# Two phases of a layer reordered: normalising, transposing and top-2 routing of token batches, and the tile loop of attention, with one GpSimd wait kept in the first batch

## The chip, the core and the metric

One core of one Trainium2 chip. The metric is the device time of one execution in microseconds. Five engines run their own instruction streams in program order and meet through semaphores: TensorE (PE, with its weight loads PEld), VectorE (DVE), ScalarE (ACT), GpSimd (POOL) and SyncE (SP), which issues most transfers.

## The reference, cut to what matters

```python
x = L0_attn_hidden_states                      # (4, 1024, 256)
xn = _layernorm(x, axis=-1)
x = x + attention(xn) + ffn(xn)

# ffn: top-2 of 8 experts, plus a shared expert
scores = softmax(xf @ gate_weight.T)
topk_w, topk_idx = top_k(scores, 2)            # normalised to sum 1
g = silu(x @ w_gate[e].T) * (x @ w_up[e].T)
y = sum_e cw[t, e] * (g @ w_down[e].T) + swiglu(x, sw_gate, sw_up, sw_down)

# attention, 16 heads of 16, elu(.) + 1 on q and k
a_f = einsum('bhsd,mhde->mbhse', sq, fine_memories)     # 4 memories, each over its norm
out_fine = sum_m softmax(mean norm)_m * a_f / n_f
out_coarse = (sq @ sum_m M_m) / (sq @ sum_m z_m)
p = sigmoid(relu(coarse @ eg_w1.T + b1) @ eg_w2.T + b2)
memory = p * out_fine + (1 - p) * out_coarse
local = causal linear attention of q, k, v in chunks
out = (gate * memory + (1 - gate) * local) @ w_o.T
```

## The kernel before, in words

Three phases follow each other. **Tokens** (`tokens_phase`) goes over 4 batches of 1024 tokens, which the program numbers b = 2 to 5, each in two halves s of 512 tokens. ScalarE normalises eight tiles of 128 rows (`normed`, L441) with a scale and a shift per row that GpSimd works out from VectorE's statistics (`scale_and_shift`, L782 to L785). TensorE transposes the rows (L311), ScalarE copies the result as the high part of a split (`xT[0]`, L459), VectorE makes the low part (`xT[1]`, L656). `hidden(k)`, k = 0 to 5, makes the gate and up products of the shared expert in the order of `STEPS`; the steps 0 and 1 also hold the router's logits. ScalarE does `silu_of(k)` (L468) and `high(k)` (L478), VectorE `rows_of(k)` (gate times up, L664) and `low(k)` (L671). `down(0)` and `down(1)` (TensorE, L87 to L89) are the down projections of the halves, `residual(0)` and `residual(1)` (VectorE, L680) add the input and free the banks; `down(1)` uses the banks of `down(0)`. Between them VectorE picks the two experts of each token (L707 to L725), TensorE counts (`ranks`), VectorE turns the counts into row numbers (L733 to L747, `s_slot`), and GpSimd stores each normalised row at its two places in `d_rows` (L802, sixteen indirect stores of 128 rows a batch). In batches 2 and 3 GpSimd waits after every two stores until they have landed. Its next `scale_and_shift` stands behind them in its queue. The rows of odd and even batches lie in two buffers `xn`, so that a batch may be normalised only when the stores of two batches before have landed. The weights of the experts are split on ScalarE (L502) and VectorE (L751) in the same loop.

**Experts** (`experts_phase`) runs over 72 blocks of 128 rows and is not changed.

**Attention** (`attention_phase`) goes over 32 tiles of 128 tokens, 8 a batch, b = 1 to 4 here. One list, `attention_order`, names the items of all tiles; every engine walks the same list and does its part of each item, so that the list is the program order of all four engines. In tile i (batch b, tile t): `scores` (TensorE L1369; VectorE masks them into `probs`, L1617), `coarseT` (transposes `coarse`, L1386, copied by ScalarE, L1505), `keys`, `hidden` (L1391; ScalarE L1509), `state` 0 and 1 (L1438) with VectorE's `fold` (L1647), `oproj` of tile i-2 (TensorE L1381; VectorE adds it to `total`, L1663), `norms` of tile i+1 (L1350; ScalarE copies to `with_mem`, L1484; VectorE L1605 to L1610 gives `coarse`), `values` (L1403; ScalarE L1512), `gate` (L1431; ScalarE L1516), `local` (L1414 and L1424; VectorE L1623 to L1626), `rest` (VectorE L1631 to L1643), the two halves of `fine` of tile i-1 (VectorE L1655, then GpSimd sums them to `att`, L1702 to L1706), and `outT` of tile i-1 (TensorE L1377, ScalarE L1493). With `outT` ScalarE scales the two rows that the experts gave each token (L1500), GpSimd adds them and adds them to `total` (L1692, L1693, `s_ysum`) and issues the gather of three tiles later (L1675, L1678). Projections of the next batch (`xT`, `q`, `k`, `v`, `mask`) are spread over tiles 3 to 7 and 0 as `fill`; tiles 1 to 3 carry the least.

TensorE's results go to a ring of seven banks in the order of `RING`; each use waits until the bank's use seven places before has been read. `oproj` is read by VectorE only when the row sum is there:

```python
elif what == "oproj":
    since(dve, ready["oproj"], b * NT + t + 1)
    since(dve, s_ysum, b * NT + t + 1)
    dve.tensor_tensor(total[:, t, :], ps[:, 0:H], total[:, t, :], ALU.add).then_inc(s_sum, 1)
```

## Time and profile before

| | |
|---|---|
| three runs, us | 765.44, 771.53 (median), 1183.32 |
| profiled execution, us | 766.17 |
| its span, us; mean granted TensorE clock | 764.3; 0.958 of full speed |
| phases in the span | tokens to about 186, experts to about 359, attention to the end |
| TensorE busy (weight loads beside it) | 650.9 us, 85% (539.2) |
| VectorE, ScalarE, GpSimd busy | 507.0 (66%), 358.4 (47%), 325.7 (43%) |
| chain that ended last | TensorE 27%, VectorE 12%, issue 6%, GpSimd 4%, ScalarE 3% of the span |

Busy shares are means over phases with different limits. TensorE counts as busy from the start of a matrix product to its modelled end, so a wait shows only where nothing is in flight. The bracket behind a row of the timeline is the time that the engine stood before it and what ended it.

### The profile page before, as it was taken

Reading aid. Unit: us, or ns where it says so; the run is one execution under the profiler, and the core shown is the slowest. Engines: PE = TensorE matmul, PEld = TensorE weight load, DVE = VectorE, ACT = ScalarE, POOL = GpSimd, SP = SyncE. Lnnn points to the kernel's source line nnn. Section 1 sums busy time; section 2 is a strip of 40 time slices with the busy share of each in tenths; the row PEclk is TensorE's granted clock in tenths of the full one; section 3 lists DMA queues with packets and bytes.
Section 4 is the critical chain, followed back from the end, with each engine's and each line's share of the span. In section 5 each row is a group of like instructions: output and inputs, shape, how many; then the busy total and the mean of one; then the engine's idle time right before and its main releaser. Section 6 shows DMA issues by size and latency. Waiting matters only on the chain.

```text
span 764.3 us, 23126 instructions
## 1 busy us (share of the span) xinstructions
PE 650.9 (85%) x8226; PEld 539.2 (71%) x8226; DVE 507.0 (66%) x1362; ACT 358.4 (47%) x902; POOL 325.7 (43%) x406
## 2 busy tenths in 40 slices
PE   1979796985999999997788988889888999898882
PEld 1777775774999999996566766667666767666661
DVE  3757574476566666666577777777767676867772
ACT  4535352543344444444544645555546455454441
POOL 1143525755810000001245564666554646556763
PEclk9999999898999999998899999999989999999996
DMA  8117263624533333333300112201122102011110
GB/s 268 53 76 246 78 231 135 228 96 159 163 114 123 112 121 116 123 114 118 122 17 18 55 57 72 78 24 40 61 84 68 34 16 85 18 55 59 32 42 28
DMA packets 60109, 71.42 MB, mean 93 GB/s; under 512 B 7596, under 2 KB 55052, under 8 KB 60012
## 3 DMA queue, kind: packets, MB, share of 16 engines
q1 hardware_dynamic: 50940, 52.61, 21.2%
q0 software_dynamic: 6656, 16.86, 6.7%
q8 instruction: 69, 1.13, 0.6%
q10 hardware_dynamic: 2416, 0.59, 0.4%
q14 instruction: 28, 0.23, 0.1%
HBM read 38.45 MB, written 31.59 MB: 92 GB/s over the span
## 4 chain that ended last, share of the span: by engine, by line
PE 27%; DVE 12%; issue 6%; POOL 4%; ACT 3%; DVEq 0%; POOLq 0%; ACTq 0%
PE a_ring L1424 3%; PE a_ring L1350 3%; PE a_ring L87 3%; PE a_sums L1438 3%; DVE probs L1617 3%; PE a_ring L88 2%; PE a_ring L89 2%; PE a_ring L1381 2%; PE a_ring L1403 2%; PE a_ring L1414 2%; PE a_ring L1391 1%; DVE rest L1639 1%; DVE mem_rows L1626 1%; ACT with_mem L1484 1%; DVE state L1647 1%
## 5 line engine op out<-in xcount | busy, mean ns | idle before, releaser
L1484 ACT ACTIVATE with_mem<-a_ring 128x340 f32<-128x340 f32 x128 | 47.7, 460 | 77.6 <-PE a_ring L1350 77.6
L1692 POOL TENSOR_TENSOR yg<-yg 128x256 f32<-128x256 f32 x32 | 24.9, 777 | 125.1 <-ACT yg L1500 125.1
L1678 POOL DMA_INDIRECT yg<-d_grouped_y,from_row x64 | 71.6, 1119 | 15.5 <-issue 11.5
L1675 POOL TENSOR_TENSOR tick_a<-lane 128x1 f32<-128x1 f32 x32 | 9.5, 298 | 147.6 <-POOLq L815 145.3
L87 PE MATMUL e_up<-wb,xb 128*128 x144 | 53.0, 368 | 0.5 <-issue 0.5
L959 ACT ACTIVATE hb<-e_h 88x256 fp32r<-88x256 f32 x72 | 27.4, 381 | 52.1 <-PE e_h L934 52.1
L1702 POOL TENSOR_TENSOR mem_rows<-mem_rows 128x512 f32<-128x512 f32 x32 | 41.1, 1286 | 22.1 <-DVE mem_rows L1655 21.6
L1438 PE MATMUL a_sums<-v,k_tok 64*128 64x136 f32 x240 | 43.8, 302 | 7.2 <-DVE state L1647 7.2
L87 PE MATMUL e_y<-wd,hb 88*128 x146 | 48.6, 333 | 1.0 <-DVE hb L998 1.0
L991 DVE TENSOR_TENSOR h_sb<-e_up,silu 128x176 f32<-128x176 f32 x72 | 24.6, 341 | 35.5 <-ACT silu L954 35.5
L1617 DVE TENSOR_TENSOR probs<-a_ring,causal 128x256 f32<-128x256 f32 x128 | 47.3, 408 | 0.0
L88 PE MATMUL e_up<-wb,xb 128*128 x144 | 46.9, 326 | 0.0
L89 PE MATMUL e_up<-wb,xb 128*128 x144 | 46.9, 326 | 0.0
L802 POOL DMA_INDIRECT d_rows<-v,slot_i x32 | 32.4, 1012 | 30.3 <-DMA d_rows<-v,slot_i 22.7
L1655 DVE TENSOR_TENSOR mem_rows<-with_mem,coef 128x512 f32<-128x512 f32 x64 | 45.0, 705 | 0.0
L802 POOL DMA_INDIRECT d_rows<-sqT,slot_i x32 | 32.6, 1018 | 26.2 <-DMA d_rows<-sqT,slot_i 18.6
L87 PE MATMUL t_y<-shared_w,hT 128*128 128x256 f32 (+1 forms) x96 | 29.2, 304 | 15.8 <-DVE xn_in L680 10.8
L954 ACT ACTIVATE silu<-e_up 128x176 f32<-128x176 f32 x72 | 22.9, 318 | 41.3 <-PE e_up L89 41.3
L1438 PEld LDWEIGHTS a_sums<-v,k_tok 64*128 64x128 f32 x240 | 32.0, 187 | 13.5 <-issue 13.5
L88 PE MATMUL e_y<-wd,hb 88*128 x146 | 41.4, 284 | 0.0
L89 PE MATMUL e_y<-wd,hb 88*128 x146 | 41.4, 283 | 0.0
L998 DVE TENSOR_TENSOR hb<-e_h,hb 88x256 fp32r<-88x256 f32 x72 | 30.3, 421 | 14.7 <-ACT hb L959 12.5
(295 smaller groups left out, 2077.1 us busy)
## 6 DMA issues: line engine op xcount, KB each, us to landing
xg<-d_rows SPq DMA_DIRECT2D x77, 128.0 KB, 2.0
d_grouped_y<-y_sb SPq DMA_DIRECT2D x73, 128.0 KB, 1.8
d_base<-xn_in SPq DMA_DIRECT2D x8, 512.0 KB, 3.1
xn_in<-d_xn SPq DMA_DIRECT2D x4, 1024.0 KB, 5.6
total<-d_base SPq DMA_DIRECT2D x8, 512.0 KB, 5.1
out<-total SPq DMA_DIRECT2D x8, 512.0 KB, 4.0
mem_rows<-in_w_up SPq DMA_DIRECT2D x4, 704.0 KB
v<-in_x_tok SPq DMA_DIRECT2D x2, 1024.0 KB, 8.2
```

What stands on the lines that cost most here:

```text
L87: pe.matmul(out, a[0], b[0], start=start, stop=False)
L88: pe.matmul(out, a[0], b[1], start=False, stop=False)
L89: return pe.matmul(out, a[1], b[0], start=False, stop=stop)
L802: pool.indirect_dma_start(d["rows"], bass.IndirectOffsetOnAxis(ap=slot_i[u][:, k, t:t + 1], axis=0), xn[u][:, t, :], None).then_inc(s_sc[u ...
L959: act.activation(hb[o][0][:, :, :], ps_h[o][0:FC, 0:2 * P].rearrange("p (k n) -> p k n", k=2), ACT.Copy).then_inc(s_hh, 1)
L998: dve.tensor_tensor(hb[o][1][:, :, :], ps_h[o][0:FC, 0:2 * P].rearrange("p (k n) -> p k n", k=2), hb[o][0][:, :, :].bitcast(F32), ALU.subt ...
L1438: mm = pe.matmul(ps[:, m * HH * HE:(m + 1) * HH * HE], k_tok[of, m * P:(m + 1) * P], v1[of, t, m * HH:(m + 1) * HH, 0:HE], start=(t == 0 a ...
L1484: act.activation(with_mem[t % 2][:, j:NP:PP, :], ps[:, 0:KC * WN].rearrange("p (m w) -> p m w", m=KC), ACT.Copy).then_inc(s_with, 1)
L1617: dve.tensor_tensor(probs[:, j, :, :], ps[:, 0:4 * CH].rearrange("p (h i) -> p h i", i=CH), c["causal"][:, 0:CH].unsqueeze(1).broadcast_to ...
L1655: dve.tensor_tensor(prod[:, half, :, :].rearrange("p g n (r e) -> p g (n r) e", e=HD), with_mem[t % 2][:, half, 0:CF].rearrange("p g (m e) ...
L1678: pool.indirect_dma_start(yg[tile % GATHERS][:, k, :], None, d["grouped_y"], bass.IndirectOffsetOnAxis(ap=c["from"][:, k, tile:tile + 1], ...
L1702: link(pool.tensor_tensor(part[:, :, :, :], prod[:, :, 0:2, :], prod[:, :, 2:4, :], ALU.add))
```

## The change

No product is added or removed.

In the tokens, the first half of the next batch is normalised on ScalarE behind `silu_of(4)`, transposed on TensorE between `hidden(5)` and `down(1)`, and copied on ScalarE and VectorE behind `high(5)` and `low(5)`; its second half follows. On VectorE `rows_of(3)` stands among the picks, `rows_of(4)` behind the row numbers, `residual(0)` ahead of `rows_of(5)`; on ScalarE `high(3)` stands ahead of the weights. On GpSimd the scale and shift of batch b+2 follow the stores of batch b, and only batch 2 still waits for the landing of every two stores.

In attention, an item `rows` is split from `outT` (the scaling on ScalarE and the row sum on GpSimd) and stands at the tile's end; `outT` of tile i-2 follows the scores of tile i; all four scores come together; `rest` of tile i-1 follows them; `oproj` comes ahead of `state` 0, `hidden` behind it; both halves of `fine` follow `fold` 0; `fold` 1 comes ahead of `local`. `with_mem` and `state` get a third buffer. The gather of tile i+1 is issued behind `att` of tile i-1. The diff, cut:

```diff
...
-                    for s in range(NS):
+                    def rows_T(b, s):
...
+                                                  xn[b % 2][:, s * TS + j, kc * P:(kc + 1) * P],
...
+                    if b == 2:
+                        rows_T(2, 0)
+                    rows_T(b, 1)
...
                     hidden(5)
                     if b == B + 1:
                         early_rows()
+                    else:
+                        rows_T(b + 1, 0)
                     down(1)
...
-                    for s in range(NS):
-                        if b == 2 and s:
-                            normed(2, 0, range(TS, NT))
+                    def xT_high(b, s):
...
+                    if b == 2:
+                        xT_high(2, 0)
+                        normed(2, 0, range(TS, NT))
+                    xT_high(b, 1)
...
                     high(2)
+                    high(3)
...
                         act.activation(w[part][0][:, bass.ds((b - 2) * size, size)], st, ACT.Copy).then_inc(s_wh, 1)
                     silu_of(4)
-                    high(3)
+                    if b <= B:
+                        act.wait_ge(s_rstd, b + 2)
+                        act.wait_ge(s_xst[1 - u], (it + 1 + u) * 16)
+                        if b > 2:
+                            act.wait_ge(s_sc[1 - u], (it + u) * SCATTERED)
+                        else:
+                            act.wait_ge(s_swl, len(shared))
+                        normed(b + 1, 1 - u, range(TS))
                     high(4)
                     silu_of(5)
                     high(5)
                     if b <= B:
-                        act.wait_ge(s_rstd, b + 2)
-                        act.wait_ge(s_xst[1 - u], (it + 1 + u) * 16)
-                        if it + u:
-                            act.wait_ge(s_sc[1 - u], (it + u) * SCATTERED)
-                        else:
-                            act.wait_ge(s_swl, len(shared))
-                        normed(b + 1, 1 - u, range(NT))
+                        xT_high(b + 1, 0)
+                        normed(b + 1, 1 - u, range(TS, NT))
...
-                    for s in range(NS):
+                    def xT_low(b, s):
...
+                    if b == 2:
+                        xT_low(2, 0)
+                    xT_low(b, 1)
...
                     link(dve.tensor_reduce(r_m[:, 2, :], r_b[:, :, :], AX.X, ALU.max))
+                    rows_of(3)
                     link(dve.tensor_tensor(r_c[:, :, :], r_b[:, :, :], over_experts(r_m[:, 2, :]),
                                            ALU.is_equal))
...
                     dve.tensor_tensor(mask[:, 0:NT, :], picks[0], picks[1],
                                       ALU.add).then_inc(s_mask, 1)
-                    rows_of(3)
                     low(2)
-                    rows_of(4)
                     low(3)
...
                     dve.tensor_copy(slot_i[u][:, :, :], slot_f[:, :, :]).then_inc(s_slot, 1)
+                    rows_of(4)
                     for n, (part, st, size) in enumerate(pieces):
...
                     low(4)
+                    residual(0)
                     rows_of(5)
                     low(5)
-                    residual(0)
+                    if b <= B:
+                        xT_low(b + 1, 0)
...
-                    if b <= B:
-                        scale_and_shift(b + 1)
+                    if b == 2:
+                        scale_and_shift(3)
...
-                            if b < B and k:
-                                pool.wait_ge(s_sc[u], it * SCATTERED + 16 * TOP * (t + 1))
+                            if b == 2 and k:
+                                pool.wait_ge(s_sc[u], 16 * TOP * (t + 1))
+                    if b < B:
+                        scale_and_shift(b + 2)
...
         more = fill + [None] * 5
-        order += [("scores", b, t, j) for j in range(2)]
+        order += [("scores", b, t, j) for j in range(4)]
+        if i > 1:
+            order.append(("outT", *tiles[i - 2], 0))
         if i:
-            order.append(("fine", *tiles[i - 1], 0))
-        order += [("scores", b, t, j) for j in range(2, 4)] + [("coarseT", b, t, 0)]
+            order.append(("rest", *tiles[i - 1], 0))
+        order.append(("coarseT", b, t, 0))
         if not i:
             order += [("q", 1, 1, 0), ("q", 1, 1, 1)]
-        if i:
-            order.append(("fine", *tiles[i - 1], 1))
         if t == 0:
             order.append(("mean", b, 0, 0))
-        order += [("keys", b, t, 0), more[0], ("hidden", b, t, 0), ("state", b, t, 0), ("fold", b, t, 0)]
+        order += [("keys", b, t, 0), more[0]]
         if i > 1:
             order.append(("oproj", *tiles[i - 2], 0))
+        order += [("state", b, t, 0), ("hidden", b, t, 0), ("fold", b, t, 0)]
+        if i:
+            order += [("fine", *tiles[i - 1], j) for j in range(KC)]
         if i + 1 < len(tiles):
             order += [("norms", *tiles[i + 1], j) for j in range(NB3)]
         if t == 0:
...
             order.append(("state", b, t, 1))
         if t == 0:
             order.append(("weights", b, 0, 0))
-        order += [("local", b, t, 0), ("rest", b, t, 0)]
         if t < NT - 1:
             order.append(("fold", b, t, 1))
+        order.append(("local", b, t, 0))
         order += more[3:5]
         if i:
-            order.append(("outT", *tiles[i - 1], 0))
-    order += [("fine", B, NT - 1, 0), ("fine", B, NT - 1, 1), ("oproj", B, NT - 2, 0), ("outT", B, NT - 1, 0),
-              ("oproj", B, NT - 1, 0)]
+            order.append(("rows", *tiles[i - 1], 0))
+    order += [("outT", B, NT - 2, 0), ("rest", B, NT - 1, 0), ("fine", B, NT - 1, 0), ("fine", B, NT - 1, 1),
+              ("oproj", B, NT - 2, 0), ("rows", B, NT - 1, 0), ("outT", B, NT - 1, 0), ("oproj", B, NT - 1, 0)]
     return [x for x in order if x]
...
-        with_mem = [sb(f"with_mem{q}", [P, NP, WN]) for q in range(2)]
+        with_mem = [sb(f"with_mem{q}", [P, NP, WN]) for q in range(3)]
...
-        state = [sb(f"state{h}", [P, KC, HH * HE]) for h in range(2)]
+        state = [sb(f"state{h}", [P, KC, HH * HE]) for h in range(3)]
...
-                                               sqT[:, m, t * P + h * CH:t * P + (h + 1) * CH], state[h][:, m, :],
+                                               sqT[:, m, t * P + h * CH:t * P + (h + 1) * CH],
+                                               state[(2 * t + h) % 3][:, m, :],
...
+                    if what == "rows":
+                        tile = (b - 1) * NT + t
+                        rows = yg[tile % GATHERS]
+                        act.wait_ge(s_ga[tile % GATHERS], 16 * TOP * (tile // GATHERS + 1))
+                        for k in range(TOP):
+                            ins = act.activation(rows[:, k, :], rows[:, k, :], ACT.Copy,
+                                                 scale=c["cw"][:, k, tile:tile + 1])
+                        ins.then_inc(s_yc, 1)
...
-                        since(act, s_prod, b * KC * NT + KC * (t - 1))
-                        act.activation(with_mem[t % 2][:, j:NP:PP, :],
+                        since(act, s_prod, b * KC * NT + KC * (t - 2))
+                        act.activation(with_mem[((b - 1) * NT + t) % 3][:, j:NP:PP, :],
...
-                        tile = (b - 1) * NT + t
-                        rows = yg[tile % GATHERS]
-                        act.wait_ge(s_ga[tile % GATHERS], 16 * TOP * (tile // GATHERS + 1))
-                        for k in range(TOP):
-                            ins = act.activation(rows[:, k, :], rows[:, k, :], ACT.Copy,
-                                                 scale=c["cw"][:, k, tile:tile + 1])
-                        ins.then_inc(s_yc, 1)
...
                     elif what == "fold":
                         since(dve, ready["state"], b * STATES + 2 * t + j + 1)
-                        since(dve, ready["local"], b * NT + t + j)
-                        dve.tensor_tensor(state[1 - j][:, :, :].rearrange("p k (h e) -> p k h e", e=HE),
+                        since(dve, ready["local"], b * NT + t)
+                        dve.tensor_tensor(state[(2 * t + j + 1) % 3][:, :, :].rearrange("p k (h e) -> p k h e", e=HE),
...
-                    if what == "outT":
+                    if what == "rows":
...
                         pool.tensor_tensor(total[:, t, :], total[:, t, :], rows[:, 0, :],
                                            ALU.add).then_inc(s_ysum, 1)
-                        if tile + GATHERS < B * NT:
-                            since(pool, s_ysum, b * NT + t + 1)
-                            fetch(tile + GATHERS)
...
                         pool.tensor_tensor(att[:, :], att[:, :], rest[:, :], ALU.add).then_inc(s_att, 1)
+                        tile = (b - 1) * NT + t
+                        if tile and tile - 1 + GATHERS < B * NT:
+                            since(pool, s_ysum, b * NT + t)
+                            fetch(tile - 1 + GATHERS)
...
```

## Rows read from the trace of the kernel before

**Rows 1.** TensorE's timeline, attention, batch 2, tiles 1 to 3 (start, us, engine, line)
```profile
479.89 0.91 PE L1369 MATMUL a_ring<-sqT,masked 32*64 32x64 f32 x64
...
489.99 0.91 PE L1369 MATMUL a_ring<-sqT,masked 32*64 32x64 f32 x64
...
491.84 0.62 PE L1391 MATMUL a_ring<-coarseT,w 128*64 128x128 f32 x4 [0.35 <-ACT coarseT L1505]
...
493.02 0.70 PE L1438 MATMUL a_sums<-v,k_tok 64*128 64x136 f32 x4 [0.56 <-DVE state L1647]
...
495.05 0.86 PE L1350 MATMUL a_ring<-memory_or_stage,sqT 32*128 32x170 f32 x16 [0.27 <-DVE probs L1617]
...
500.99 0.91 PE L1369 MATMUL a_ring<-sqT,masked 32*64 32x64 f32 x64
...
512.04 0.90 PE L1369 MATMUL a_ring<-sqT,masked 32*64 32x64 f32 x64
```

**Rows 2.** timeline of GpSimd in tile 2 of that batch
```profile
491.42 0.82 POOL L1692 TENSOR_TENSOR yg<-yg 128x256 f32<-128x256 f32 x1 [2.15 <-ACT yg L1500]
...
493.52 1.46 POOL L1678 DMA_INDIRECT yg<-d_grouped_y,from_row  x1
...
496.25 1.29 POOL L1702 TENSOR_TENSOR mem_rows<-mem_rows 128x512 f32<-128x512 f32 x1
...
498.44 0.92 POOL L1706 TENSOR_TENSOR att<-att,rest 128x256 f32<-128x256 f32 x1
```

**Rows 3.** timeline of VectorE in tile 2 of that batch
```profile
491.69 0.83 DVE L1643 TENSOR_TENSOR rest<-mem_rows,rest 128x256 f32<-128x256 f32 x1
...
492.45 0.42 DVE L1647 TENSOR_TENSOR state<-a_sums,same_head 128x272 f32<-128x272 f32 x1
...
495.68 0.41 DVE L1663 TENSOR_TENSOR total<-a_ring,total 128x256 f32<-128x256 f32 x1
```

**Rows 4.** timeline of TensorE, longer tiles of batch 2, one of batch 4
```profile
514.22 0.44 PE L1386 MATMUL a_ring<-ident,coarse 128*128 128x128 f32 x2 [1.27 <-DVE a_xT L1552]
...
540.41 0.65 PE L1391 MATMUL a_ring<-coarseT,w 128*64 128x128 f32 x4 [1.13 <-DVE probs L1617]
...
551.91 0.65 PE L1391 MATMUL a_ring<-coarseT,w 128*64 128x128 f32 x4 [1.33 <-DVE probs L1617]
...
728.21 0.41 PE L1377 MATMUL a_ring<-ident,att 128*128 128x128 f32 x2 [0.49 <-POOL att L1706]
```

**Rows 5.** timeline of TensorE, tokens, batches 3 to 5
```profile
77.13 0.38 PE L87 MATMUL t_y<-shared_w,hT 128*128 128x256 f32 x1 [1.23 <-DVE hT L671]
...
87.35 0.36 PE L87 MATMUL t_y<-shared_w,hT 128*128 128x256 f32 x1 [2.92 <-DVE xn_in L680]
...
93.24 1.04 PE L311 MATMUL t_a<-ident,sqT 128*128 128x128 f32 x8
...
96.26 0.48 PE L87 MATMUL t_g<-xT,shared_w 128*104 128x512 f32 x1
...
133.68 1.97 PE L311 MATMUL t_a<-ident,v 128*128 128x128 f32 x8 [4.63 <-ACT v L441]
```

**Rows 6.** timeline of GpSimd, tokens
```profile
82.50 0.69 POOL L782 TENSOR_TENSOR varp<-meanvar,ln_eps 128x8 f32<-128x8 f32 x1 [1.49 <-DMA d_rows<-sqT,slot_i]
...
85.30 0.20 POOL L785 TENSOR_TENSOR shift<-shift,rstd 128x8 f32<-128x8 f32 x1
...
151.48 0.99 POOL L802 DMA_INDIRECT d_rows<-sqT,slot_i  x1 [0.30 <-issue]
```

**Rows 7.** timeline of ScalarE, tokens, before batch 5
```profile
131.56 4.04 ACT L441 ACTIVATE v<-v,shift,rstd 128x256 f32<-128x256 f32 x8 [8.51 <-POOL shift L785]
```

**Rows 8.** two lines of VectorE: count, ns min/median/max, first and last start, forms
```profile
L1643 DVE TENSOR_TENSOR rest<-mem_rows,rest x32: 424/832/922, 384.5 to 746.8; 128x256 f32<-128x256 f32 x32
...
L1655 DVE TENSOR_TENSOR mem_rows<-with_mem,coef x64: 672/674/1211, 385.8 to 748.3; 128x512 f32<-128x512 f32 x64
```

**Rows 9.** windows: length, busy us of the five engines, clock, DMA share, GB/s
```profile
130.00:140.00 10.00, 5.02 (x20) 4.25 (x21) 2.43 (x4) 6.20 (x12) 7.59 (x11) 0.66 0.86 268
```

More of the change, by code:

```diff
@@ L1131 @@
 GATHERS = 3
-NO_BANK = ("weights", "mexp", "mask", "fine", "rest", "fold", "state")
+NO_BANK = ("weights", "mexp", "mask", "fine", "rest", "rows", "fold", "state")
 RING = [x for x in ATT_ORDER if x[0] not in NO_BANK]
@@ L1460, in walk @@
                     if what not in ("xT", "q", "k", "v", "keys", "outT", "coarseT", "hidden", "values", "gate",
-                                    "mexp", "norms"):
+                                    "mexp", "norms", "rows"):
                         continue
@@ L1544, in walk @@
                     bb, t = b, n
-                    if what in ("mexp", "v", "coarseT", "keys", "hidden", "outT", "values", "gate", "mask"):
+                    if what in ("mexp", "v", "coarseT", "keys", "hidden", "outT", "values", "gate", "mask", "rows"):
                         continue
@@ L1603, in walk @@
                         since(dve, s_with, b * NB3 * NT + NB3 * (t + 1))
-                        both = with_mem[t % 2]
+                        both = with_mem[((b - 1) * NT + t) % 3]
                         link(dve.tensor_scalar(rn[:, :, :, :].rearrange("p g n r -> p g (n r)"),
@@ L1655, in walk @@
                         dve.tensor_tensor(prod[:, half, :, :].rearrange("p g n (r e) -> p g (n r) e", e=HD),
-                                          with_mem[t % 2][:, half, 0:CF].rearrange("p g (m e) -> p g m e", e=HD),
+                                          with_mem[((b - 1) * NT + t) % 3][:, half, 0:CF].rearrange("p g (m e) -> p g m e", e=HD),
                                           coef[:, half, :, :].rearrange("p g n r -> p g (n r)").unsqueeze(3)
```

2 lines of the change are left out of this document (1 added, 1 removed).

## The prediction

> **What bounds the kernel now.** I read the page first (TensorE is busy 85% of the span, no other engine over 66%), then the timeline of TensorE in each of the three phases with the idle time ahead of each group, then VectorE, ScalarE and GpSimd over the same stretches. The experts' phase has no gap on TensorE and the change does not touch it, so two phases remain. Tile t is 128 tokens, batch b is 1024; the token phase counts its batches 2 to 5.
>
> In the attention phase, tiles 1, 2 and 3 of the second batch start at 479.89, 489.99, 500.99, and the next at 512.04: they take 10.10, 11.00 and 11.05 us [rows 1]. The reader is to see in the middle one that TensorE waits three times, 0.35 for ScalarE's copy of `coarseT`, 0.56 for VectorE's `fold` and 0.27 for VectorE's last `probs`: 1.18 us, so TensorE's own work is 9.8. GpSimd in the same tile runs without a break from 491.42 to 499.36 (498.44 + 0.92): two row adds, two gather issues, three adds for `att`, 7.94 us [rows 2]. It is hidden, since nothing that VectorE or TensorE does early in the next tile waits for its end. In longer tiles, which carry projections of the next batch, TensorE waits 1.27, 1.13 and 1.33 us once each, always for VectorE, whose `rest` stands ahead of the work that TensorE needs; the last tiles have little TensorE work and already wait for GpSimd's `att` (0.49) [rows 4].
>
> In the token phase TensorE waits 1.23 us before `down(0)` and 2.92 before `down(1)`, and needs 3.02 (93.24 to 96.26) to transpose the next batch, because its second half waits for the first half's copies [rows 5]. At the last boundary there is a larger wait: ScalarE stands 8.51 us until GpSimd has the scale and shift of batch 5 [rows 7], and TensorE stands 4.63 [rows 5].
>
> **Attention, step by step.** The instructions are the same; their order changes. VectorE does all four `probs` right behind `local`, `rest` of the tile before goes behind them, `fold` 1 ahead of `local`; TensorE does `hidden` behind `oproj` and `state` 0. So each of the three releasers above is moved ahead of its waiter, and I cost those waits at zero. What is late next: VectorE's `oproj` of tile i-2 now stands ahead of `fold` 0 and both `fine` of tile i-1, and it waits for GpSimd's row sum of i-2, which GpSimd does behind `att` of i-2 and the gather issue. That closes a loop once a tile: GpSimd 7.94 [rows 2], then VectorE's `oproj` 0.41, `fold` 0.42 [rows 3] and two `fine` of 0.67 [rows 8], 2.17, less some 0.2 since neighbours overlap (in rows 3 `state` starts at 492.45, before 491.69 + 0.83 = 492.52), and 0.1 for the hand-over: 10.0 us. TensorE's 9.8 in the middle tile is below that, so the short tiles go at 10.0. Tiles 1 to 3 then gain 32.15 - 30.0 = 2.15 in each of three batches, 6.4. The last batch's short tiles I leave at nothing: GpSimd sets their pace before and after. Each longer tile carries one to four projections beside the middle tile's kind of work, so TensorE needs over 10 us there, the loop has slack, and the waits of 1.27, 1.13 and 1.33 go: 3.73 three times, 11.2. Sum 17.6.
>
> Left at nothing: the third buffers of `with_mem` and `state` (no instruction); ScalarE's two row copies at the tile's end (ScalarE is 47% busy; if they came late, GpSimd's row add would wait for them, each us straight in the loop); the gather issued behind `att`, one tile less ahead (two tiles, 20 us, stay as cover; if it landed later, ScalarE's queue would stand). In the kernel's tail, `fine` of tile 6 falls some 2 us later and the row add no longer stands between `att` and the last sum, about 2 earlier.
>
> That VectorE and GpSimd disturb each other is in the rows: `rest`'s subtraction starts at 491.69, inside GpSimd's add of 491.42 + 0.82 = 492.24, and takes 0.83, where its shortest takes 0.42 [rows 2, 3, 8]. In the new order `rest` lies beside the row adds with two products instead of one. Bounds for the loop: 10.0, and 11.0 if all of `rest` and those adds exclude each other. I take 10.0, since 7.94 was itself measured with one such meeting in it. The Trainium skill, "SBUF — State Buffer", section "SBUF: two separate sides", says that a VectorE instruction with two SBUF inputs and a GpSimd instruction that reads SBUF lock one port pair for their whole length, and the other stands until it is free. By that rule the 0.83 is 0.55 of standing and one run, and the trace agrees (492.24 + 0.42 is 492.66, measured end 492.52); it speaks against this change, and its result is the second case below.
>
> **Tokens, step by step.** (a) Batch 4 starts when its rows are normalised, and they need GpSimd's scale and shift, ready at 85.50 (85.30 + 0.20) because the first batch's sixteen stores are waited for in pairs until 82.50 [rows 6]. That stays. Slots come about 1.0 us earlier (`rows_of(4)` and the 1.23 wait go), so 84.5. But ScalarE now waits for it in batch 3 ahead of `high(4)`, `silu(5)` and `high(5)`; behind ScalarE stand VectorE's `low(4)`, `residual(0)`, `rows_of(5)`, `low(5)`, TensorE's transposes and `down(1)`, and SyncE's store of the sums. From 84.5: four of eight normalising rows, half of 4.04 [rows 7], to 86.5; then that queue, 4.6 (the 2.92 of [rows 5] for its last three and half a residual, 1.7 for the rest), to 91.1; `down(1)` took 5.9 (87.35 to 93.24), and 6.6 here since TensorE stood some 8 us and at 133.68, after standing, eight transposes take 1.97 against 1.04 [rows 5], in a stretch granted 0.66 of full speed [rows 9]: 97.7; the transposes of the second half, 1.0: 98.7. Before it was 96.26: **2.4 lost**, whatever batch 3 gained.
> (b) Batch 4 to 5: the 1.23 goes; `residual(0)` moves ahead of `low(5)`, 0.8 of the 2.92; half the transposes fall into what is left of it, 3.02 - 1.05 = 1.97: together 4.0. The 8.51 goes: stores of batch 3 are no longer waited for, sixteen at 1.29 (0.99 and 0.30 of issue [rows 6]) are 20.6 us, so from 85 they end at 106, and the scale of batch 5 is there before ScalarE asks (at 131.56 - 8.51 = 123.05 before [rows 7], some 8 us earlier now, by its place in the order and batch 4's shift). TensorE's 4.63 and two cold groups of transposes, 2 x 0.93: 6.5.
> (c) Batch 5: again 1.23, and 0.8 since the tables no longer wait for `residual(0)`. The experts start that much earlier.
> Sum: 2.4 - 4.0 - 6.5 - 2.0 = -10.1.
>
> 766.17 - 17.6 - 10.1 = **738.5 us**. The profiled execution of 766.17 (764.3 span and 1.9 around it) lies between the lowest run, 765.44, and the median of the three, 771.53; a median of the new kernel may lie a few us above the sum in the same way.
>
> **The rivals.** *Locks lengthen the loop by 1 us:* it is paid in 9 short tiles of three batches and some 6 of the last, 15 us: 753.5. For it speak the 0.83 of [rows 8], against it that GpSimd is idle while `oproj`, `fold` and `fine` run.
> *The loop gets much longer, and the kernel slower:* `fine` has taken 1.21 [rows 8] instead of 0.67, two of them 1.08; if each of GpSimd's five adds stands 0.41 too, as `rest` does, 2.05 more: 13.1 us, 15 x 3.1 = 46 lost against the forecast: 785. From 1.85 us on the gain is gone. Against it: in rows 2 no add is as long.
> *The new wait in batch 3 is longer:* collisions with the batch loads, which start earlier too, could end the first stores 8 us later: 746.5.
> *TensorE alone sets the pace:* row sums come in time, short tiles take their 9 to 9.8 and the last ones 8.5, and cold stretches go: 13 less, 725.5.
> *Attention does not gain:* as many waits on a bank or buffer come as go; only the tokens gain: 756.
>
> **How the numbers follow.** 2% (15.3 us) is about what a measurement of this kernel can tell from no change: 750.8 and 781.5. Chances: forecast 0.52 (728 to 749), lock 0.14, slow loop 0.06, longer wait 0.10, TensorE alone 0.10, no attention gain 0.08. Faster: 0.52 + 0.10 + 0.10 and a third of the lock case, 0.76; slower 0.06; within 2% 0.18. The range 726 to 756 leaves out the slow loop and the outer edges.
>
> **What would show it.** Short attention tiles at 10.0 with VectorE's `oproj` waiting for GpSimd's `total`, and no wait of `hidden` and `fold`; longer tiles without their 1.1 to 1.3. In the tokens ScalarE waiting some 10 us for GpSimd ahead of batch 4 and none ahead of batch 5; phase end about 10 us earlier. Wrong would be: a short tile over 10.5, a bank wait in the longer tiles, or a first batch whose stores end after 85.

## The result, and the profile after

| | before | after |
|---|---|---|
| median of 10 runs, us | 770.53 | 726.31 |
| lowest and highest, us | 762.32, 1183.32 | 724.36, 730.02 |
| profiled span, us | 764.3 | 724.4 |
| start of attention in the span, us | 363.63 | 352.25 |
| from there to the end, us | 400.7 | 372.1 |

The ratio is 0.947, with a 95% interval of 0.9436 to 0.9504: faster. It leaves out executions more than 1.5% above the fastest, the one of 1183.32 among them. The forecast was 738.5 with a range of 726 to 756. The direction is right, the size is not: the span lost 39.9 us where the sum had 27.7, and the median lies 0.3 us inside the range, with three of the ten executions outside it. Of the 12.2 us missed, 1.3 lie in the tokens (11.4 gained, 10.1 forecast) and 10.9 in attention (28.5 gained, 17.6 forecast).

The page after, its span, the busy times and the chain that ended last:

```profile
span 724.4 us, 23121 instructions
PE 643.4 (89%) x8226; PEld 538.5 (74%) x8226; DVE 526.2 (73%) x1362; ACT 356.7 (49%) x902; POOL 309.8 (43%) x406
PE 35%; DVE 8%; issue 3%; POOL 3%; ACT 2%; DVEq 0%; POOLq 0%; ACTq 0%
```

TensorE's busy time fell only from 650.9 to 643.4: what went is time in which it stood. The timeline of TensorE after, the first scores of tiles 2 to 5 of batch 2 (start, duration, then the instruction), answers [rows 1, 4]:

```profile
471.00 1.16 PE L1393 MATMUL a_ring<-sqT,masked 32*64 32x64 f32 x64
481.08 1.09 PE L1393 MATMUL a_ring<-sqT,masked 32*64 32x64 f32 x64
491.22 0.92 PE L1393 MATMUL a_ring<-sqT,masked 32*64 32x64 f32 x64
503.97 1.15 PE L1393 MATMUL a_ring<-sqT,masked 32*64 32x64 f32 x64
```

Tiles 2 and 3 take 10.08 and 10.14, and the longer tile 4 takes 12.75 (before: 11.00, 11.05, 14.41). In tiles 2 to 6 the timeline shows no wait of TensorE at all. VectorE in tile 3, from the same timeline:

```profile
483.55 0.58 DVE L1658 SCALAR_TENSOR_TENSOR coef_c<-half_gate,e_t 128x16 f32<-128x16 f32 x1
484.16 0.80 DVE L1660 SCALAR_TENSOR_TENSOR coef<-rn,e_t,mw 128x64 f32<-128x64 f32 x1
485.33 0.42 DVE L1669 TENSOR_TENSOR rest<-mem_rows,rest 128x256 f32<-128x256 f32 x1
485.67 0.41 DVE L1689 TENSOR_TENSOR total<-a_ring,total 128x256 f32<-128x256 f32 x1
486.36 1.28 DVE L1681 TENSOR_TENSOR mem_rows<-with_mem,coef 128x512 f32<-128x512 f32 x2
```

and GpSimd, to be read beside [rows 2]:

```profile
483.34 0.74 POOL L1718 TENSOR_TENSOR yg<-yg 128x256 f32<-128x256 f32 x1
484.16 0.72 POOL L1719 TENSOR_TENSOR total<-total,yg 128x256 f32<-128x256 f32 x1
487.72 1.27 POOL L1725 TENSOR_TENSOR mem_rows<-mem_rows 128x512 f32<-128x512 f32 x1 [2.84 <-DVE mem_rows L1681]
```

The reader is to see that `oproj` (L1689) follows `rest` without a wait: the row sum that it needs ended at 484.88, 0.8 us earlier. GpSimd is the one that stands, 2.84 us. The forecast's loop is there, but it does not set the pace of this tile. It does from tile 5 of the last batch on, where TensorE has less work, and GpSimd stands only 2.15, the time of VectorE's part with its hand-overs. There the timelines of GpSimd and VectorE read:

```profile
696.55 1.28 POOL L1725 TENSOR_TENSOR mem_rows<-mem_rows 128x512 f32<-128x512 f32 x1 [2.15 <-DVE mem_rows L1681]
703.07 0.73 POOL L1719 TENSOR_TENSOR total<-total,yg 128x256 f32<-128x256 f32 x1
703.90 0.42 DVE L1689 TENSOR_TENSOR total<-a_ring,total 128x256 f32<-128x256 f32 x1 [1.49 <-POOL total L1719]
704.59 1.28 DVE L1681 TENSOR_TENSOR mem_rows<-with_mem,coef 128x512 f32<-128x512 f32 x2
705.96 1.26 POOL L1725 TENSOR_TENSOR mem_rows<-mem_rows 128x512 f32<-128x512 f32 x1 [2.15 <-DVE mem_rows L1681]
```

GpSimd works from 696.55 to 703.80, 7.25; VectorE follows from 703.90 to 705.87, 1.97; the next turn starts at 705.96. The loop is 9.41 long, not 10.0. In tiles 1, 2 and 3 of batch 2 GpSimd stands 3.11, 2.24 and 2.84 at this place, so the loop has 1.0, 0.1 and 0.7 us of slack there.

The tokens: GpSimd, ScalarE and TensorE around the start of batch 4, and TensorE at that of batch 5 (compare [rows 5, 6, 7]):

```profile
81.61 0.20 POOL L801 TENSOR_TENSOR varp<-meanvar,ln_eps 128x8 f32<-128x8 f32 x1 [1.49 <-DMA d_rows<-sqT,slot_i]
84.15 2.07 ACT L447 ACTIVATE sqT<-skT,shift,rstd 128x256 f32<-128x256 f32 x4 [12.61 <-POOL shift L804]
86.28 1.97 PE L311 MATMUL t_a<-ident,sqT 128*128 128x128 f32 x8 [8.78 <-ACT sqT L447]
90.71 0.58 PE L87 MATMUL t_y<-shared_w,hT 128*128 128x256 f32 x1 [2.46 <-DVE hT L688]
97.44 0.47 PE L87 MATMUL t_g<-xT,shared_w 128*104 128x512 f32 x1
124.42 0.38 PE L87 MATMUL t_y<-shared_w,hT 128*128 128x256 f32 x1 [1.35 <-DVE hT L688]
129.60 0.48 PE L87 MATMUL t_g<-xT,shared_w 128*104 128x512 f32 x1
```

ScalarE stands 12.61 us ahead of batch 4 for GpSimd's scale and shift, which stood for the landing of the first batch's stores, and TensorE stands 8.78 behind it. Ahead of batch 5 ScalarE does not stand, and TensorE's longest wait is the 1.35 shown.

### The profile page after: what moved, and what is told of

The parts are those of the page before. It is cut to its first block, busy times and chain, and to the rows that moved or that the text cites. A ratio compares the mean times of both kernels' runs of the same rounds, so it can differ in the third digit from the quotient of the medians.

```text
span 724.4 us, 23121 instructions
## 1 busy us (share of the span) xinstructions
PE 643.4 (89%) x8226; PEld 538.5 (74%) x8226; DVE 526.2 (73%) x1362; ACT 356.7 (49%) x902; POOL 309.8 (43%) x406
## 3 DMA queue, kind: packets, MB, share of 16 engines
q8 instruction: 69, 1.13, 0.6%
## 4 chain that ended last, share of the span: by engine, by line
PE 35%; DVE 8%; issue 3%; POOL 3%; ACT 2%; DVEq 0%; POOLq 0%; ACTq 0%
PE a_sums L1463 4%; PE a_ring L87 4%; PE a_ring L1405 4%; PE a_ring L1449 3%; PE a_ring L1374 3%; PE a_ring L1393 3%; PE a_ring L89 3%; PE a_ring L88 3%; PE a_ring L1427 2%; PE a_ring L1415 2%; PE a_ring L1438 2%; DVE a_xT L1578 1%; DVE probs L1643 1%; ACT with_mem L1518 1%; PE a_ring L1401 1%
## 5 line engine op out<-in xcount | busy, mean ns | idle before, releaser
L1704 POOL DMA_INDIRECT yg<-d_grouped_y,from_row x64 | 61.4, 959 | 15.6 <-issue 10.8
L1643 DVE TENSOR_TENSOR probs<-a_ring,causal 128x256 f32<-128x256 f32 x128 | 45.1, 414 | 3.2 <-PE a_ring L1393 2.7
L1681 DVE TENSOR_TENSOR mem_rows<-with_mem,coef 128x512 f32<-128x512 f32 x64 | 41.0, 680 | 0.0
L1019 DVE TENSOR_TENSOR hb<-e_h,hb 88x256 fp32r<-88x256 f32 x72 | 30.3, 421 | 14.5 <-ACT hb L980 12.3
L1463 PEld LDWEIGHTS a_sums<-v,k_tok 64*128 64x128 f32 x240 | 32.0, 187 | 11.7 <-issue 10.9
L1405 PE MATMUL a_ring<-wo,attT 128*128 128x256 f32 x128 | 36.9, 413 | 3.7 <-ACT attT L1527 1.5
L1449 PE MATMUL a_ring<-ident,valT 128*128 128x68 f32 x256 | 35.3, 279 | 2.0 <-ACT valT L1538 2.0
```

Of the source, the lines that this page charges most:

```text
L1405: mm = pe.matmul(ps[:, 0:H], attT[t % 2][:, m, :], c["wo"][:, m, :], start=(m == 0), stop=(m == KC - 1))
L1449: mm = pe.matmul(ps[:, 0:NH * HE].rearrange("p (m g n) -> p m g n", m=KC, g=PP)[:, :, g, :], valT[:, g, :], pick.rearrange("p (m r) e -> p ...
L1463: mm = pe.matmul(ps[:, m * HH * HE:(m + 1) * HH * HE], k_tok[of, m * P:(m + 1) * P], v1[of, t, m * HH:(m + 1) * HH, 0:HE], start=(t == 0 a ...
L1643: dve.tensor_tensor(probs[:, j, :, :], ps[:, 0:4 * CH].rearrange("p (h i) -> p h i", i=CH), c["causal"][:, 0:CH].unsqueeze(1).broadcast_to ...
L1681: dve.tensor_tensor(prod[:, half, :, :].rearrange("p g n (r e) -> p g (n r) e", e=HD), with_mem[((b - 1) * NT + t) % 3][:, half, 0:CF].rea ...
L1704: pool.indirect_dma_start(yg[tile % GATHERS][:, k, :], None, d["grouped_y"], bass.IndirectOffsetOnAxis(ap=c["from"][:, k, tile:tile + 1], ...
```

## The experiments

The tile times below are differences of the starts of the first scores in TensorE's timeline, as above. A tile 0 is the first tile of a batch.

**1. The kept wait taken away.**

```diff
-                            if b == 2 and k:
-                                pool.wait_ge(s_sc[u], 16 * TOP * (t + 1))
```

> GpSimd doesn't wait for the landing of the first batch's row stores either. If that wait is what holds batch 4 (scale and shift ready at 84.1 us in the profile after, ScalarE standing 12.6 us ahead of its normalising, TensorE 8.78 behind it): sixteen stores at 1.27 from 40 us end at 60, the scale of batch 4 is there before ScalarE asks at 71.5, batch 3 takes 32.2 us from first product to first product as batch 4 does in the profile after (97.44 to 129.60) instead of 44.35: 12.2 us less, about 714 us. Rival, the rows of batch 4 or the stores' own traffic are late then (16 stores in flight beside the batch loads): ScalarE stands at the same place for VectorE's statistics or a landing instead, gain under 6 us, over 720.

Measured: 718.33 (715.45 to 719.35), 8.0 below the kernel after; the profiled span is 713.6, 10.8 below. GpSimd, ScalarE and TensorE in the timeline:

```profile
65.07 0.20 POOL L801 TENSOR_TENSOR varp<-meanvar,ln_eps 128x8 f32<-128x8 f32 x1 [2.99 <-DVE meanvar L577]
72.37 2.07 ACT L447 ACTIVATE sqT<-skT,shift,rstd 128x256 f32<-128x256 f32 x4
85.84 0.48 PE L87 MATMUL t_g<-xT,shared_w 128*104 128x512 f32 x1
```

The scale is begun at 65.07 instead of 81.61, ScalarE takes it without a wait, and batch 4 begins at 85.84 instead of 97.44, 32.0 behind batch 3. So the kept wait holds batch 4, and its price is 8 (medians) to 11 us (traces); the rival falls.

**2. The wait kept, the first half of batch 4 normalised late.**

```diff
                     silu_of(4)
+                    if b == 3:
+                        high(4)
+                        silu_of(5)
+                        high(5)
                     if b <= B:
...
-                    else:
+                    elif b != 3:
                         rows_T(b + 1, 0)
                     down(1)
+                    if b == 3:
+                        rows_T(b + 1, 0)
```

> The wait stays, but in batch 3 alone the first half of batch 4 is normalised on ScalarE behind high(5), and transposed on TensorE behind down(1), as the kernel before had it in all batches. If the stall is passed on to down(1) by ScalarE's queue, as the prediction has it (4.6 us of queue behind the normalising, then down(1) of 6.6 and the transposes): down(1) runs while ScalarE still waits, normalising starts at 84.2 as before, and batch 4 begins at about 92.5 instead of 97.4: 5 us less, about 721 us. Rival, the queue is no loss because normalising is the last to end anyway: within 1.5 us of 726.

Measured: 726.68 (725.57 to 728.49), as the rival had it, but not for its reason. GpSimd, ScalarE and TensorE:

```profile
64.08 0.96 POOL L828 DMA_INDIRECT d_rows<-sqT,slot_i  x1 [9.06 <-DMA d_rows<-sqT,slot_i]
83.92 0.20 POOL L808 TENSOR_TENSOR varp<-meanvar,ln_eps 128x8 f32<-128x8 f32 x1 [3.67 <-DMA d_rows<-sqT,slot_i]
82.99 0.39 PE L87 MATMUL t_y<-shared_w,hT 128*128 128x256 f32 x1 [2.23 <-DVE hT L695]
86.47 2.08 ACT L449 ACTIVATE sqT<-skT,shift,rstd 128x256 f32<-128x256 f32 x4 [4.26 <-POOL shift L811]
93.47 0.51 PE L87 MATMUL t_g<-xT,shared_w 128*104 128x512 f32 x1
```

`down(1)` now runs inside the stall (from 82.99), and from the normalising to the first product it is 7.0 us instead of 13.3. So ScalarE's queue did pass the stall on to `down(1)`, as the prediction had it. But the last store pairs landed 2.3 later (one pair held GpSimd for 9.06), batch 4 began only 4.0 earlier, and this was gone before the end: batch 4 took 33.4 instead of 32.2, the experts from their first transposes to attention 176.6 instead of 175.2, tile 0 of the first batch 23.16 instead of 21.56. In the seven traces with the wait and the tokens of the kernel after (after, runs 3 and 5 to 9) the scale is begun between 78.23 and 82.04, so that 83.92 lies outside; tile 0 of the first batch varies with the clock that it meets (runs 3 and 4). Whether those losses follow from the edit stays open.

**3 and 4. Each phase alone.** The kernel after with the attention of before, and with the tokens of before.

> Token phase of the kernel after, attention of the kernel before. By the two profiles the start of attention moved from 363.63 to 352.25: 11.4 us gained, about 759 us, if attention doesn't care when it starts. By the prediction 10.1. Rival, the first tile of attention, which took 21.56 instead of 18.84 in the profile after at a lower granted clock (0.73 against 0.87), is slow because it starts at another point of the work before it and not because of its new order: then it is slow here too and the gain is 8.7, about 762.

> Attention of the kernel after, token phase of the kernel before. By the two profiles attention to the end took 400.7 us before and 372.1 after: 28.5 gained, about 742 us; by the prediction 17.6, about 753. Rival, the two changes share a part (the granted clock of the first tile): up to 31, about 739, if that tile takes its 18.8 here.

Measured: 761.21 (753.76 to 773.59), and 738.11 (735.77 to 740.54). The ratios to the kernel before are 0.986 [0.980, 0.992] and 0.962 [0.954, 0.969], some 10 and 30 us of 770, about the 41 us of both together. Attention from its start to the end took 372.1 us in run 4, as in the kernel after. The first tile is as both rivals had it, slow in run 3 and quick in run 4. The median of run 3 does not decide between 759 and 762, since four of its ten executions took 753.76 to 754.51. The stretch of tile 0 of the first batch, run 3 ahead of run 4 (the columns are span, busy TensorE, weight loads, VectorE, ScalarE, GpSimd, then the granted clock):

```profile
353.60:376.70 23.10, 19.40 (x204) 14.86 (x204) 9.53 (x28) 11.03 (x24) 3.11 (x5) 0.66 0.27 97
```

```profile
362.00:380.80 18.80, 14.74 (x202) 11.35 (x203) 9.60 (x29) 11.11 (x24) 3.24 (x5) 0.87 0.34 122
```

The old order has the slow tile here and the new one the quick one, the other way about than in the two kernels (18.84 before, 21.56 after). Between these two orders, then, this tile's time comes from the clock that it meets. It is 18.3 to 23.4 in all ten traces in which TensorE still stands there 2.8 to 2.9 us for `qmean`; run 8 takes that wait away.

**5 and 6. GpSimd's part of the loop lengthened.** One add into a buffer that nobody reads, and two of them (range(2)) in the second kernel:

```diff
                         pool.tensor_tensor(att[:, :], att[:, :], rest[:, :], ALU.add).then_inc(s_att, 1)
+                        for _ in range(1):
+                            link(pool.tensor_tensor(spare[:, :], c["wo"][:, 0, :], c["wo"][:, 0, :], ALU.add))
```

> GpSimd does one more add of 128x256 (about 0.72 us, 0.8 with its hand-over) behind att in every tile; it writes an unused buffer. Theory of the prediction, the loop of GpSimd and VectorE sets the pace of the short tiles: each tile of 10.1 us or less becomes 0.8 longer, some 15 tiles, 12 us: 738. Rival, from the profile after: TensorE sets it (no wait of TensorE in tiles 2 and 3 of 10.08 and 10.17), and the loop is only 9.41 long, as it shows where it does bind, in tiles 5 and 6 of the last batch: tiles 2 and 3 become 10.2 at most, tiles 5 and 6 of the last batch become 10.2, its tiles 3 and 4 follow: 3 to 4 us in all, 730.

> Two more such adds, 1.6 us a tile. Theory of the prediction: 15 tiles by 1.6 and the 10.2 and 10.6 us tiles too, over 26 us: 752 or more. Rival (loop of 9.41 with 0.7 of slack below TensorE's 10.1): the loop becomes 11.0, short tiles of the batches with projections lose 0.7 to 0.9, tiles 5 and 6 lose 0.8 and 0.4 less what the long tiles 4 and 7 give back, tiles 2 to 6 of the last batch 1 to 2: about 15 us, 741.

Measured: 734.31 (731.04 to 737.70) and 755.03 (746.77 to 755.88). TensorE in tile 3 of batch 2, one add and then two:

```profile
485.99 0.85 PE L1428 MATMUL a_ring<-probs,v 64*32 64x64 f32 x64 [1.30 <-DVE total L1690]
```

```profile
491.20 0.85 PE L1428 MATMUL a_ring<-probs,v 64*32 64x64 f32 x64 [1.85 <-DVE total L1690]
```

With one add, tiles 2 and 3 of batch 2 take 9.83 and 11.17, 21.0 together, 0.8 above 20.2 (0.7 in batch 3, nothing in the first). The add took 0.61, 0.69 with its hand-over, and GpSimd's turns start 10.04 and 10.14 apart in tiles 1 to 3 of batch 2: that is TensorE's own pace, and with the 0.1 of slack in tile 2 used up, TensorE stands 1.30 in tile 3. In the last batch the turns are 9.92 to 9.97 apart. Tiles 1 to 6 of the last batch lose 2.2 in all and the tail 1.6, which I had left out. The traced execution is only 4.5 above that of the kernel after (731.04 and 726.51), and so near the rival; what lengthened the two of 736.94 and 737.70 no trace shows. It is not the 12 of the prediction's theory either.

With two, the total is what that theory had (over 26, measured 28.7), for another reason. GpSimd in tiles 2 and 3 of batch 2:

```profile
481.93 1.27 POOL L1726 TENSOR_TENSOR mem_rows<-mem_rows 128x512 f32<-128x512 f32 x1 [2.15 <-DVE mem_rows L1682]
492.57 1.27 POOL L1726 TENSOR_TENSOR mem_rows<-mem_rows 128x512 f32<-128x512 f32 x1 [2.15 <-DVE mem_rows L1682]
```

The loop binds (GpSimd stands 2.15) and is 10.64 long there. But tile 3, of 14.44, has 12.5 of TensorE's busy time where the same tile has 9.7 with one add. The windows of that tile with two adds, from the end of the wait:

```profile
491.20:492.90 1.70, 1.70 (x72) 1.47 (x72) 1.67 (x5) 0.66 (x2) 0.33 (x1) 1.00 0.00 0
492.90:498.80 5.90, 5.90 (x31) 4.97 (x30) 2.58 (x7) 1.24 (x3) 5.14 (x8) 0.50 0.01 3
```

From 492.9 the granted clock is 0.50 of full speed, the lower of its two levels (1.2 and 2.4 GHz), for the rest of the tile. Such a tile comes once in each of batches 2 to 4 (busy 2.7, 3.6 and 2.9 more), and a second one of the last batch loses 1.4 in this way: 10.6 us. By an estimate that takes them off, the total is about 744, near the rival's 741, though its loop of 11.0 is 10.6 here. The four executions point the same way: 746.77 at a mean granted clock of 0.949, the others 754.3 to 755.9 at 0.931 to 0.939.

**7. `rest` ahead of the scores.**

```diff
+        if i:
+            order.append(("rest", *tiles[i - 1], 0))
         order += [("scores", b, t, j) for j in range(4)]
         if i > 1:
             order.append(("outT", *tiles[i - 2], 0))
-        if i:
-            order.append(("rest", *tiles[i - 1], 0))
```

> rest of the tile before goes back ahead of the scores on VectorE (all four probs then end some 2.3 us later); everything else as after. If the longer tiles gained because VectorE's rest no longer stood ahead of the work that TensorE needs, their waits for VectorE come back, up to 1.2 us in tiles 4, 6 and 7 and 0.3 in tile 5, and about 0.3 in short ones: 8 to 14 us more, 735 to 740. Rival: oproj, state and hidden now stand between the scores and the first use of probs, so that the longer wait falls into work that is there: within 3 us of 726.

Measured: 791.27 (785.26 to 798.97), some 63 to 65 us more than the kernel after and slower than the kernel before (ratio 1.025 [1.015, 1.035]). Both theories were far too low. TensorE in tile 4 of batch 2, and the window behind its wait (the traced execution is the longest of the four, the other three took 785.26 to 793.57, so that the split below is of a long one):

```profile
523.30 0.50 PE L87 MATMUL a_ring<-a_xT,wqkv 128*128 128x512 f32 x1 [2.00 <-DVE probs L1643]
525.54 1.91 PE L1405 MATMUL a_ring<-wo,attT 128*128 128x256 f32 x4
523.40:530.00 6.60, 6.60 (x37) 4.70 (x38) 3.52 (x9) 1.95 (x5) 0.13 (x1) 0.74 0.01 2
```

VectorE's `probs`, by which the banks of the scores come free, end late, and TensorE stands 0.6 to 2.0 us for them in 28 of the 32 tiles. Its waits from the first product of attention to the start of the last tile sum to 55.8 us, against 19.2 in the kernel after: 36.6 of the 72.8 by which the spans differ (797.2 and 724.4). The other half comes behind the waits: `oproj` takes 1.91 instead of 1.03, in a window with a mean granted clock of 0.74, and the tile's busy time is 14.5 where the undisturbed tile 4 has 12.6. So taking this one item back costs about twice what the whole new order of attention had gained, and a split of that gain by edits is no sum.

**8. `mean` later in tile 0.**

```diff
-        if t == 0:
-            order.append(("mean", b, 0, 0))
...
             order += [("fine", *tiles[i - 1], j) for j in range(KC)]
+        if t == 0:
+            order.append(("mean", b, 0, 0))
```

> In the first tile of a batch the item mean is moved from behind coarseT to behind fine, so that TensorE doesn't stand for VectorE's qmean (1.77 us in three batches, 2.83 in the first). If that wait is also what lets TensorE's granted clock fall there in some batches (15.04 us with 0.89 granted, 13.44 with 1.00), the first tiles take about 11.5 in each of three batches and 18 in the first: 3 x 1.8, one cold stretch of 1.6 and 2.8: 9 us less, about 717. Rival: what waits for qmean is late anyway, and the wait comes back at mean or at rest, or the clock falls without it: at most 3 us less, 723 or more.

Measured: 720.13 (718.56 to 726.80), 6.2 less, between the two forecasts. In the first batch the 2.83 goes and tile 0 takes 15.85 (15.90 and 16.02 in runs 10 and 11), 5.7 of the 7.7 us between the two profiled spans; another 1.7 lie ahead of attention, where the first batch's stores landed earlier. In the other batches the wait comes back one item on, in tile 0 of batch 3 for instance:

```profile
533.74 0.50 PE L87 MATMUL a_ring<-a_xT,wqkv 128*128 128x512 f32 x1 [1.79 <-DVE probs L1643]
```

VectorE does the late `elu` of q and `qmean` ahead of `probs`, and `k` wants a bank of the scores. Tiles 0 and 1 of batches 2 to 4 take 71.7 together instead of 72.1: nearly nothing was gained there.

**9. `hidden` back ahead of `state` and `oproj`.**

```diff
-        order += [("keys", b, t, 0), more[0]]
+        order += [("keys", b, t, 0), more[0], ("hidden", b, t, 0), ("state", b, t, 0)]
         if i > 1:
             order.append(("oproj", *tiles[i - 2], 0))
-        order += [("state", b, t, 0), ("hidden", b, t, 0), ("fold", b, t, 0)]
+        order += [("fold", b, t, 0)]
```

> hidden goes back ahead of state and oproj on TensorE, so that TensorE has less between coarseT and hidden (the kernel before stood 0.35 us there for ScalarE's copy). If TensorE sets the pace of nearly all tiles, as the profile after has it, 0.35 comes back in tiles 1, 2 and 3 of each batch, tile by tile, and where nothing else lies between in others: 12 to 25 tiles, 4 to 9 us more, 730 to 735. If the loop of GpSimd and VectorE sets the short tiles at 10.0, they stay at 10.1 and only longer ones lose: under 2 us, 726 to 728. Rival: oproj alone already covers the copy: within 1 us.

Measured: 733.77 (733.37 to 741.70), 7.5 more. TensorE in the short tile 3 of batch 2:

```profile
486.81 0.62 PE L1415 MATMUL a_ring<-coarseT,w 128*64 128x128 f32 x4 [0.40 <-DVE probs L1643]
```

A wait of 0.4 to 0.64 is back in tiles 1 to 3, which take 10.67, 10.34 and 10.18 against 10.33, 10.08 and 10.14, and tiles 4 to 7 are 0.16 to 0.21 longer each. If a loop off TensorE set the short tiles, they would not have moved. With runs 5 and 6: TensorE sets them, and the loop has little slack, 0.1 us in tile 2.

**10 and 11. Versions that beat both.** Edits 1 and 8 together; then, in addition, the last two q projections of a batch in its own tile 0:

```diff
-                    7: [("xT", a, 1, 0), ("xT", a, 1, 1), None, ("q", a, 1, 0), ("q", a, 1, 1)]}.get(t, fill)
+                    7: [("xT", a, 1, 0), ("xT", a, 1, 1)]}.get(t, fill)
...
-        if not i:
-            order += [("q", 1, 1, 0), ("q", 1, 1, 1)]
+        if t == 0:
+            order += [("q", b, 1, 0), ("q", b, 1, 1)]
```

> No wait for the landing of the first batch's row stores, and mean behind fine in the first tile of each batch, together. By the two runs alone (718.3 and 720.1 against 726.3) the sum is 14 us less, 712. Rival: the two share cold stretches of TensorE, whose place moves when the phase starts elsewhere: gain of the second under 3, 715 or more.

> As the run before, and the last two q projections of the next batch move from the end of tile 7 to behind coarseT in the next batch's first tile, where the first batch has them already. In the run with mean moved alone, TensorE stood 1.8 us in the first tiles of batches 2 to 4 for VectorE's probs, which stood behind the elu of q and qmean. If that is their cause, these waits go: 3 x 1.8 = 5.4, with some tail of cold stretches up to 8: 704 to 707. Rival: the wait for q's elu only comes back behind the two q (k needs the buffer that they fill), as it does for no time in tile 0 of the first batch: 710 to 712.

Measured: 709.61 (708.36 to 713.73) and 706.21 (704.76 to 708.84), ratios to the kernel before 0.923 [0.918, 0.928] and 0.918 [0.913, 0.923]. The first two edits add up (16.7 against 8.0 + 6.2). The third takes 3.4 more; the waits for `probs` and `qmean` in tile 0 are gone, and what remains there in batches 2 to 4 is 0.83 to 1.48 for ScalarE's copy of `valT` and 0.40 to 0.89 for `a_xT`.

## Why the prediction was right in sign and short in size

**Tokens: right, by its steps in (a), as sums in (b) and (c).** (a) Batch 4 began 1.2 us later (97.44 against 96.26), 2.4 forecast. Scale ready at 84.1 (84.5), normalised at 86.2 (86.5), `down(1)` from 90.71 (91.1): each within 0.4. The one term too long is `down(1)`: 5.9, not 6.6. The 5.9 of [rows 5] already held a stretch at the lower clock behind a wait (mean granted clock 0.71 there, and 0.71 over the 5.9 after), and I had added a second. (b) From batch 4 to batch 5, 42.28 became 32.16: 10.1, forecast 10.5. (c) Batch 5 to the start of attention, 2.4, forecast 2.0. In both the sum is nearer than its terms: the 1.23 ahead of `down(0)` did not go whole, 0.64 of it is left in batch 4 and 0.29 in batch 5. The signs asked for are there: ScalarE waits 12.6 us ahead of batch 4, none ahead of batch 5. That the kept wait holds batch 4 is shown by run 1, and that ScalarE's queue passes it on to `down(1)` by run 2. That batch 5 gained by the moved scale and shift is read from ScalarE's wait, which went; no run takes that edit back alone.

**Attention: by groups of tiles, in us of the two traces.**

| tiles | forecast | measured |
|---|---|---|
| 1 to 3 of three batches | 6.4 | 8.1 |
| 4 to 7 of three batches | 11.2 | 14.1 |
| tile 0 of four batches | 0 | 3.3 |
| 1 to 6 of the last batch | 0 | 2.9 |
| the end | 0 | 0.1 |

*Short tiles: right number, wrong step.* The 10.0 came out (10.08 and 10.14 in tiles 2 and 3 of batch 2), but by luck: as TensorE's own pace, which I had at 9.8, not as the loop. The 1.7 above the forecast lie in the first batch, where TensorE had less to do and tile 1 takes 8.08, less than the loop's 9.41: its three tiles gained 4.1 instead of 2.15. The sign that the prediction asked for, VectorE's `oproj` waiting for the row sum, stands in the last batch (1.48 from tile 5 on) and once in batch 3 (0.69 in tile 6), in no short tile of the first three batches. The loop's VectorE term was right (2.0, measured 1.97), its GpSimd term was not: 7.94 in [rows 2] holds a gather issue of 1.46 and a last add of 0.92, which take 0.95 and 0.73 in the last batch after, where GpSimd needs 7.25 in all. I carried durations of one order into another in which the neighbours stand elsewhere. The locks that the second case feared are there: `coef_c` and `coef` take 0.58 and 0.80 beside GpSimd's row adds, and end 0.05 and 0.08 behind them (483.34 + 0.74, 484.16 + 0.72). Where no add meets them, in the last batch, they take 0.22 and 0.28:

```profile
700.61 0.22 DVE L1658 SCALAR_TENSOR_TENSOR coef_c<-half_gate,e_t 128x16 f32<-128x16 f32 x1
700.87 0.28 DVE L1660 SCALAR_TENSOR_TENSOR coef<-rn,e_t,mw 128x64 f32<-128x64 f32 x1
```

This agrees with the Trainium skill, "SBUF — State Buffer", section "SBUF: two separate sides", by which the one stands while the other holds the shared port pair. They cost nothing here: TensorE shows no wait in this tile. The prediction's working of the 0.83 was not exact: 0.55 of standing and a whole run of 0.42 are 0.97, so less than a whole run is left when the add ends.

*Longer tiles: the term was mis-sized.* I took the largest wait of each of tiles 4, 6 and 7, 3.73 a batch [rows 4], and left the small ones out. In tiles 4 to 7 of batch 2 before, TensorE's waits in its timeline are 1.66, 0.39, 1.13 and 1.79, together 4.97; after, 0.59 are left. The small ones of before, beside [rows 4] and two of 0.16:

```profile
521.55 0.85 PE L1403 MATMUL a_ring<-probs,v 64*32 64x64 f32 x64 [0.23 <-DVE total L1663]
529.73 0.65 PE L1391 MATMUL a_ring<-coarseT,w 128*64 128x128 f32 x4 [0.39 <-DVE probs L1617]
557.67 1.11 PE L1424 MATMUL a_ring<-ident,valT 128*128 128x68 f32 x8 [0.30 <-ACT valT L1512]
```

The difference, 4.4, is what each of the first two batches gained. The third gained 5.3, since its tile 4 before (15.65) also had a stretch at the lower clock (0.89 in the mean).

*Tile 0: left at nothing without a reason.* The order itself brings little there. TensorE still stands 1.77 for `qmean`, and stood 1.87 before; in batch 2, before and then after:

```profile
467.58 0.95 PE L1341 MATMUL a_ring<-norm_bd,qmean 128*128 128x32 f32 x4 [1.87 <-DVE qmean L1573]
450.50 0.60 PE L1365 MATMUL a_ring<-norm_bd,qmean 128*128 128x32 f32 x4 [1.77 <-DVE qmean L1599]
```

The rest is the granted clock. The windows of tile 0 of batches 2 and 3 of the kernel after:

```profile
447.20:460.70 13.50, 11.36 (x203) 8.86 (x202) 11.41 (x29) 7.83 (x21) 5.30 (x8) 1.00 0.05 16
536.80:551.90 15.10, 12.97 (x202) 9.81 (x201) 11.32 (x32) 8.64 (x21) 6.13 (x8) 0.89 0.05 16
```

Same instructions, same wait: 13.44 at 1.00, or 15.04 at 0.89. In the four traces with this attention (after, runs 1, 2 and 4) tile 0 of batches 2 to 4 is quick four times and slow eight times, 14.5 in the mean; with the order of before (before and run 3) it is 15.4 to 15.5 five times and 17.01 once. So some 1.2 a batch can be counted on; the 3.3 of the two traces is partly luck. Half of a slow tile's 1.6 comes back in tile 1, which takes 9.52 behind the slow tile of the kernel after and 10.33 behind its quick ones. Tile 0 of the first batch, 18.8 to 23.2 in these traces in either order, tells nothing.

*Last batch: a wrong reading.* "GpSimd sets their pace before and after" held for tiles 5 and 6 only (9.42 and 9.50, then 9.41 twice). In tiles 2 to 4 of that batch before, TensorE's timeline has the three waits of [rows 1], and they went: 11.00, 10.10 and 9.93 became 10.07, 9.29 and 8.68.

Of the rivals, "TensorE alone sets the pace" (725.5, 0.10) came nearest in time and in mechanism, but for the last tiles, where the loop does bind. Apart from `rest` (run 7), `mean` (run 8) and `hidden` (run 9), no run takes an item of the attention order back alone, so what each is worth is not shown.

## What to carry to other kernels

Ask of a loop that you have computed whether it binds. Where it does, each engine of it stands for just the other's part (2.15 us here) and the busiest engine waits too. Where the busiest engine shows no wait, the loop is slack, and its length should be read in a stretch where it is not. Add up all waits of a tile, small ones too, and look at every tile of the pattern, the first and the last batch among them. A wait that holds one engine (here GpSimd, for the first stores) costs what its next result is worth to those behind it: 8 us here, for stores that the later batches issue without any wait.

## What the runs showed of the hardware that was not expected

A wait of TensorE can cost no more than its length or, in the cases here, 1.6 to 3.6 us beyond it. At the same place of the same tile, a wait of 1.30 left the granted clock at 1.00, and one of 1.85 was followed by 5.9 us at 0.50 (runs 5 and 6; busy time 2.7 to 3.6 longer). A wait of 1.77 in tile 0 was followed by either (13.44 or 15.04). Run 7 has waits of up to 2.0 in nearly every tile: some 63 us for moving one item of 2 us on VectorE.

The landing of row stores, waited for in pairs, held GpSimd for 1.49 to 5.62 us in the kernel after and once for 9.06 in run 2. In the seven traces with that wait and those tokens batch 4 begins between 95.24 and 98.15.

What met a GpSimd add on VectorE ended shortly behind it. In the kernel before, the last subtraction of `rest` (256 elements a partition) began inside a GpSimd add 21 times of 32, took 0.83 to 0.92 instead of 0.42, and ended 0.27 to 0.29 behind the add every time.
